# Attention pairs of a nine-block network: sixteen 32x32 score tiles, negated Q, a part of the exponentials straight from PSUM

**Profiler page.** The page is one execution under the profiler, slowest core; times in us unless marked ns, Lnnn a source line. Parts: engine busy times, 40 slices in busy tenths (PEclk is TensorE's granted clock), DMA queues, the critical chain, the costliest instruction groups (busy, mean ns, idle before and its releaser), DMA issues.

```text
span 974.1 us, 20287 instructions
## 1 busy us (share of the span) xinstructions
PE 855.4 (88%) x7590; PEld 584.9 (60%) x7590; DVE 658.8 (68%) x1609; ACT 477.4 (49%) x866; POOL 233.5 (24%) x268
## 2 busy tenths in 40 slices
PE   3889767898897899569979999888699999999998
PEld 2455435565555455444545556555578888888886
DVE  3589845898325588878973555474866777676766
ACT  0355533453211444455545545366566666666665
POOL 4466412543112345905431012120200000000000
PEclk9899999999998999989998999996899999999999
DMA  6200002000001000000010000000000000000001
GB/s 263 87 2 3 2 0 87 3 2 2 1 1 28 17 2 3 2 1 1 3 39 23 0 1 1 1 1 1 18 9 25 24 24 24 24 24 24 24 24 43
DMA packets 8881, 21.09 MB, mean 22 GB/s; under 512 B 1731, under 2 KB 6084, under 8 KB 8422
## 3 DMA queue, kind: packets, MB, share of 16 engines
q1 hardware_dynamic: 7344, 16.28, 5.3%
q10 hardware_dynamic: 1462, 3.76, 1.0%
HBM read 18.98 MB, written 1.05 MB: 21 GB/s over the span
## 4 chain that ended last, share of the span: by engine, by line
PE 73%; DVE 15%; ACT 6%; issue 5%; DMA 1%; ACTq 0%; DVEq 0%; POOL 0%; POOLq 0%
PE PS L1757 9%; PE PS L1759 9%; PE PS L1758 9%; PE PS L1620 5%; PE PS L1597 5%; PE PS L1749 3%; PE PS L1631 3%; PE PS L1732 2%; PE PS L1729 2%; PE PS L1572 2%; PE PS L1640 2%; DVE arena L1142 2%; PE PS L1539 2%; PE PS L1692 2%; PE PS L1570 2%
## 5 line engine op out<-in xcount | busy, mean ns | idle before, releaser
L484 POOL TENSOR_TENSOR arena<-KT,hm 128x1024 f32<-128x1024 f32 x64 | 121.6, 1904 | 145.7 <-PE PS L1605 51.1
L1317 DVE TENSOR_TENSOR arena<-arena,PS 128x512 f32<-128x512 f32 x128 | 88.0, 687 | 79.4 <-ACT arena L798 68.5
L805 ACT ACTIVATE HH<-arena 128x512 fp32r<-128x512 f32 x128 | 81.0, 633 | 99.4 <-DVE arena L1317 99.4
L601 ACT ACTIVATE arena<-PS 128x512 f32<-128x512 f32 x128 | 69.7, 594 | 121.8 <-PE PS L1620 121.8
L1757 PE MATMUL PS<-XH,EH 128*128 128x512 f32 x256 | 100.1, 391 | 0.7 <-DVE arena L1317 0.7
L1758 PE MATMUL PS<-XL,EH 128*128 128x512 f32 x256 | 99.7, 389 | 0.0
L1759 PE MATMUL PS<-XH,EL 128*128 128x512 f32 x256 | 99.6, 389 | 0.0
L1137 DVE TENSOR_REDUCE mx<-PS 128x16 f32<-128x1024 f32 x64 | 78.2, 1223 | 29.5 <-PE PS L1605 12.8
L1310 DVE TENSOR_TENSOR HL<-arena,HH 128x512 fp32r<-128x512 f32 x128 | 87.6, 684 | 0.1
L1620 PE MATMUL PS<-ident,arena 128*128 128x128 f32 x512 | 71.7, 284 | 9.1 <-ACT arena L594 9.1
L1142 DVE TENSOR_TENSOR arena<-PS,mx 128x1024 f32<-128x1024 f32 x64 | 77.6, 1212 | 0.7
(11 more groups left out here) (295 smaller groups left out, 1611.0 us busy)
## 6 DMA issues: line engine op xcount, KB each, us to landing
ctx<-ctx_T_dram SPq DMA_DIRECT2D x12, 512.0 KB, 3.8
EW<-experts_dram SPq DMA_DIRECT2D x32, 192.0 KB, 2.4
W<-pack_dram ACTq DMA_DIRECT2D x1, 2882.0 KB, 14.8
X<-x_dram SPq DMA_DIRECT2D x1, 1024.0 KB, 6.5
arena<-ctx_tok_dram SPq DMA_DIRECT2D x1, 1024.0 KB, 4.9
out_dram<-X SPq DMA_DIRECT2D x4, 256.0 KB, 2.2
W<-pack_dram SPq DMA_DIRECT2D x1, 536.0 KB, 3.9
arena<-mask_qk_dram ACTq DMA_DIRECT2D x1, 512.0 KB
```

The source lines that it names most:

```text
L484: pool.tensor_tensor(Kx[:, par, :, :].rearrange("p b (h k) -> p b h k", k=S), KT64[:, 2 * p:2 * p + 2, :].unsqueeze(2).to_broadcast([P, 2, ...
L805: act.activation(HH[:, g, :], Hf[:, g, :], ACT.Copy).then_inc(hh_sb, 1)
L1317: dve.tensor_tensor(Hf[:, g, :], sG[:, g % 2, :], PS[:, 2 + g % 2, :], ALU.mult).then_inc(hf_sb, 1)
```

**Timings so far.**

| | before |
|---|---|
| time, median of 3 | 976.51 us |
| profiled execution: its own time, span | 975.84 us, 974.1 us |
| busy over the span | PE 855.4 us (88%), DVE 658.8 (68%), ACT 477.4 (49%), POOL 233.5 (24%) |
| granted clock of PE, mean | 0.963 |
| from one pair's maxima to the next, as two starts in mid-block show | L0A 3.83 us, L1A 4.07, L2A 4.24, L2F 3.90 |
| DVE for a pair: maxima, subtraction, reciprocal (means) | 1.223, 1.212, 0.945 us |
| ACT for a pair: copies out of PSUM, exponential (means) | 2 x 0.594, 1.057 us |
| POOL for a pair: spreading K (mean) | 1.904 us |

**Task.**

```python
q, k, v = heads(x @ Wq), heads(ctx @ Wk), heads(ctx @ Wv)     # (32, 16, 64, 8)
s = einsum("bhqd,bhkd->bhqk", q, k) * scale                    # scale 8**-0.5; 128**-0.5 in L2A
s = s + mask                # L0A, L2F causal, L2A a given mask, L1A none
p = exp(s - s.max(-1)); p = p / p.sum(-1)
x = x + merge(einsum("bhqk,bhkd->bhqd", p, v)) @ Wo (+ bo)     # bo in L1A and L2A only
```

**Modification.** Q is scaled by minus the softmax scale as it leaves PSUM, masks are positive, and DVE takes minima. `Kx` has 4 head blocks for each batch instead of 8; the scores of a pair come from sixteen 32x32 tiles with 256 columns each, into the first half of banks 0 to 3, the same for every pair. DVE shifts 12 heads; the other four (bank 3) are exponentiated by ACT directly from PSUM, one instruction of 64 columns for each head, with the minimum as bias (`tail_exps`, between the copies of pair t-1 and the exponential of pair t). The scores of pair p wait for the shift and the tail exponentials of pair p-1. The product of the keep factor and the causal mask is made once (`kc`), and the output bias of L1A and L2A is added to X by POOL ahead of the pairs instead of by a matmul for each pair.

```diff
 L0A, L0F, L1A, L1F, L2A, L2F, L2M, L3A, L3F = range(9)
 ATT = {L0A: 0, L1A: 1, L2A: 2, L2F: 3}
-BIAS = {L0F: 0, L1F: 1, L3A: 2}
+BIAS = {L0F: 0, L1A: 1, L1F: 2, L2A: 3, L3A: 4}
+BROW = {L0F: 0, L1F: 1, L3A: 2, L1A: 3, L2A: 4}
 NU = NPAIR // 2
+NH = 12 * S
+QSCALE = {L0A: -8 ** -0.5, L1A: -8 ** -0.5, L2A: -128 ** -0.5}
 FFN = {L0F: 0, L1F: 1}
 
 NORMS = [1, 1, 1, 1, 1, 1, 1, 1, 1]
...
         CL = ctx2[:, :, :, :, :].rearrange("p r b a s -> p (r b a) s")
         LA = arena[0:16, 0:512].rearrange("p (n d) -> p n d", n=4)
         LB = arena[0:16, 512:1024].rearrange("p (n d) -> p n d", n=4)
-        Kx = arena[:, 0:2048].rearrange("p (r b c) -> p r b c", r=2, b=2)
+        Kx = arena[:, 0:1024].rearrange("p (r b c) -> p r b c", r=2, b=2)
         PR = arena[:, 4096:6144].rearrange("p (r c) -> p r c", r=2)
 
 
...
             pick(sel2f[:, :, :], zero[0:2, 0:P].rearrange("p (b q) -> p b q", b=2), [[-1, 2], [0, S]], 0, 1)
 
             pool.wait_ge(consts, 20)
-            pick(causalf[0:64, :], causalf[0:64, :], [[-1, S]], 0, 1, ALU.is_ge, -1e9)
+            pick(causalf[0:64, :], causalf[0:64, :], [[-1, S]], 0, 1, ALU.is_ge, 1e9)
             pool.wait_ge(consts, 21)
-            pick(causalf[64:128, :], causalf[64:128, :], [[-1, S]], 0, 1, ALU.is_ge, -1e9)
+            pick(causalf[64:128, :], causalf[64:128, :], [[-1, S]], 0, 1, ALU.is_ge, 1e9)
             for h in range(2):
                 pool.memset(Oz[64 * h:64 * h + 64, 16 + 8 * h:24 + 8 * h], 1.0).then_inc(consts, 1)
 
...
                     pool.wait_ge(k_sb, made(k, p))
                     wait(pool, sc_ps, NPAIR * a + p - 1)
-                    if k == L0A:
-                        pool.tensor_scalar(kd[:, par, :], identb[:, :], keep[:, p:p + 1], None, ALU.mult).then_inc(kd_sb, 1)
                     pool.tensor_tensor(Kx[:, par, :, :].rearrange("p b (h k) -> p b h k", k=S),
-                                       KT64[:, 2 * p:2 * p + 2, :].unsqueeze(2).to_broadcast([P, 2, 8, S]),
-                                       hm8[:, :].unsqueeze(1).unsqueeze(3).to_broadcast([P, 2, 8, S]),
+                                       KT64[:, 2 * p:2 * p + 2, :].unsqueeze(2).to_broadcast([P, 2, 4, S]),
+                                       hm4[:, :].unsqueeze(1).unsqueeze(3).to_broadcast([P, 2, 4, S]),
                                        ALU.mult).then_inc(kx_sb, 1)
 
                 pipelined([(-1, spread)])
...
                             rstd_twice(k, g, ve[:, 0, :, :], 0)
                         else:
                             rstd_of(k, g, 0, t)
+                if k in BIAS:
+                    add_bias(k)
                 if k in ATT:
                     pairs(k)
-                if k in BIAS:
-                    add_bias(k)
                 if k == L2M:
                     for g in range(NG):
                         context_rstd(g)
...
             def pairs(k):
                 a = ATT[k]
                 nc_ = 1024
-                scale = {L0A: 8 ** -0.5, L1A: 8 ** -0.5, L2A: 128 ** -0.5, L2F: 8 ** -0.5}[k]
+
+                def tail_exps(p, par):
+                    act.wait_ge(mx_sb, NPAIR * a + p + 1)
+                    wait(act, pt_ps, 2 * (NPAIR * a + p - 1))
+                    for h in range(4):
+                        ins = act.activation(PR[:, par, NH + S * h:NH + S * h + S], PS[:, 3, S * h:S * h + S], ACT.Exp, scale=-1.0,
+                                             bias=mx[:, par, 12 + h:13 + h])
+                    ins.then_inc(tail_sb, 1)
 
                 def exps(p, par):
                     act.wait_ge(sub_sb, NPAIR * a + p + 1)
-                    act.activation(PR[:, par, 0:nc_], PR[:, par, 0:nc_], ACT.Exp, scale=scale).then_inc(exp_sb, 1)
+                    act.activation(PR[:, par, 0:NH], PR[:, par, 0:NH], ACT.Exp, scale=-1.0).then_inc(exp_sb, 1)
 
                 def probs_out(p, par):
                     n = nc_ // P // 2
...
                                        PS[:, 4 + half, 0:n * P].rearrange("p (n q) -> p n q", n=n),
                                        ACT.Copy).then_inc(pt_sb, 1)
 
-                pipelined([(1, probs_out), (0, exps)])
+                pipelined([(1, probs_out), (0, tail_exps), (0, exps)])
 
             def half_root(u, n):
                 act.wait_ge(ss_sb, u + 1)
...
                     act.activation(KT64[:, 4 * u:4 * u + 4, :].rearrange("p b k -> p (b k)"), PS[:, 6, 0:256], ACT.Identity,
                                    scale=col("c_kn")).then_inc(k_sb, 1)
                     act.activation(QT[:, 2 * u:2 * u + 2, :].rearrange("p j q -> p (j q)"), PS[:, 5, 0:256], ACT.Identity,
-                                   scale=col("c_qn")).then_inc(q_sb, 1)
+                                   scale=qns[:, 0:1]).then_inc(q_sb, 1)
 
                 turned_out(0)
                 squares(0)
...
                     act.wait_ge(q_ps, NG * a + g + 1)
                     qdst = QT[:, :, :].rearrange("p (g j) q -> p g (j q)", j=PPG)[:, g]
                     if k == L1A:
-                        act.activation(qdst, PS[:, 0, :], ACT.Identity, bias=col("c_bq")).then_inc(q_sb, 1)
+                        act.activation(qdst, PS[:, 0, :], ACT.Identity, bias=bqs[:, 0:1], scale=QSCALE[k]).then_inc(q_sb, 1)
                     else:
-                        act.activation(qdst, PS[:, 0, :], ACT.Copy).then_inc(q_sb, 1)
+                        act.activation(qdst, PS[:, 0, :], ACT.Copy, scale=QSCALE[k]).then_inc(q_sb, 1)
                 elif k == L0F:
                     for c in range(4):
                         act.wait_ge(h_ps, 5 * g + 2 + c)
...
             settle()
             made(dve.tensor_tensor(hm8[:, :], hm16[:, 0:8], hm16[:, 8:16], ALU.add))
             made(dve.tensor_scalar(keep[:, :], mq_i[:, :], 0.0, None, ALU.is_equal))
-            made(dve.tensor_scalar(mqk[:, :, :], mqk_i[:, :, :], 0.0, -1e20, ALU.is_equal, ALU.mult))
+            made(dve.tensor_scalar(mqk[:, :, :], mqk_i[:, :, :], 0.0, 1e20, ALU.is_equal, ALU.mult))
             made(dve.tensor_scalar(mk[:, :, :], mk_i[:, :, :], 0.0, -1e30, ALU.is_equal, ALU.mult))
             made(dve.tensor_reduce(dB[:, :], mB[:, :, :].rearrange("p c b -> p b c"), AX, ALU.add))
             made(dve.tensor_reduce(dD[:, :], mD[:, :, :].rearrange("p c b -> p (c b)"), AX, ALU.add))
             made(dve.tensor_reduce(dR[:, :], mR[:, :, :].rearrange("p m r -> p r m"), AX, ALU.add))
             settle()
+            made(dve.tensor_tensor(hm4[:, :], hm8[:, 0:4], hm8[:, 4:8], ALU.add))
+            made(dve.tensor_tensor(kc[:, :, :], causalf[:, :].unsqueeze(1).to_broadcast([P, NPAIR, S]),
+                                   keep[:, :].unsqueeze(2).to_broadcast([P, NPAIR, S]), ALU.mult))
+            made(dve.tensor_scalar(bqs[:, :], col("c_bq"), QSCALE[L1A], None, ALU.mult))
+            made(dve.tensor_scalar(qns[:, :], col("c_qn"), -8 ** -0.5, None, ALU.mult))
             made(dve.tensor_scalar(dB[:, :], dB[:, :], -2.0, col("c_scale"), ALU.mult, ALU.mult))
             for n, name in enumerate(("L2_q", "L2_k", "L2_v")):
                 made(dve.tensor_tensor(BD[:, n, :, :], w(name).unsqueeze(1).to_broadcast([P, 16, 8]),
...
             def pairs(k):
                 a = ATT[k]
-                nh, nk = 16, 64
-                nc_ = nh * nk
-                def score_view(par):
-                    return PSf[:, 1024 * par:1024 * par + nc_].rearrange("p (h k) -> p h k", h=nh)
-
-                def maxima(p, par):
+                scores = PS[:, 0:4, 0:256].rearrange("p r (h k) -> p r h k", k=S)
+
+                def minima(p, par):
                     dve.wait_ge(sc_ps, NPAIR * a + p + 1)
-                    dve.tensor_reduce(mx[:, par, 0:nh], score_view(par), AX, ALU.max).then_inc(mx_sb, 1)
+                    dve.tensor_reduce(mx[:, par, :].rearrange("p (r h) -> p r h", r=4), scores, AX, ALU.min).then_inc(mx_sb, 1)
 
                 def shift(p, par):
                     dve.wait_ge(mx_sb, NPAIR * a + p + 1)
                     wait(dve, pt_ps, 2 * (NPAIR * a + p - 1))
-                    dve.tensor_tensor(PR[:, par, 0:nc_].rearrange("p (h k) -> p h k", h=nh), score_view(par),
-                                      mx[:, par, 0:nh].unsqueeze(2).to_broadcast([P, nh, nk]),
+                    dve.tensor_tensor(PR[:, par, 0:NH].rearrange("p (r h k) -> p r h k", r=3, k=S), scores[:, 0:3],
+                                      mx[:, par, 0:12].rearrange("p (r h) -> p r h", r=3).unsqueeze(3).to_broadcast([P, 3, 4, S]),
                                       ALU.subtract).then_inc(sub_sb, 1)
 
                 def reciprocals(p, par):
...
                         dve.wait_ge(zr_sb, p // PPG + 1)
                         dve.tensor_tensor(Zr[:, p, 32:D], Zr[:, p, 32:D], o[:, 32:D], ALU.add).then_inc(x_ready, 1)
                     else:
+                        if k in BIAS:
+                            dve.wait_ge(bias_sb, NG * BIAS[k] + p // PPG + 1)
```

(68 more changed lines are left out.)

**Outcome.** Change in run time: +4.3%.

The changed kernel takes 1020.58 us (median of 4 runs, 1014.13 to 1028.23) against 978.35 us before (4 runs); the ratio is 1.0432, 95% interval 1.0339 to 1.0525. It is slower by 42 us. The four runs of the changed kernel differ with the granted clock of TensorE: 1014.13 and 1016.11 us at 0.966 and 0.963, 1025.05 and 1028.23 us at 0.950 and 0.945. The profiled one is the longest of them, 1028.23 us, with a span of 1026.5 us.

What follows compares the result with a forecast made beforehand. It took a new loop of waits through PE, DVE and ACT's small exponentials to bound each pair at 4.7 us (4.2 in L1A), adding 36 us over four blocks, other effects about cancelling: 1016 us, 80% range 990 to 1045.

Steps and rivals of the forecast that it cites:

- a ring that the change closes: Scores, mask, values, sums, transposes, last copy, small exponentials, back to scores: 4.7 us a pair with handoffs, 4.2 in L1A.
- mask 0.54: Masking of a pair's scores, in the loop of waits: 0.54 us a pair, absent in L1A.
- values and sums 0.58 + 0.44: PE's matmuls for values and sums, in the loop of waits: 0.58 plus 0.44 us a pair.
- The sixteen score tiles: Scores of a pair on PE: about 0.6 us, near the 0.58 of 32 small matmuls, instead of 1.02.
- 1.02 + 0.59: PE's transposes at 1.02 us and ACT's last copy at 0.59 us, in the loop of waits.
- The tail: Four small exponentials on ACT before the next scores: estimated 0.2 us each in a run, 0.8 together.
- all handoffs: Passing between engines round the loop of waits, included without its own figure in the 4.7 us a pair.
- the sum said 36: Added time in the four attention blocks, 16 pairs each: 14 + 13 + 7 + 2 = 36 us more.
- the pace before: Time a pair took before the change: 3.83 us in L0A, 3.90 in L2F, 4.24 in L2A, 4.07 in L1A.
- a shorter filling of the pipeline: Gain expected to be about cancelled by building the combined mask and adding the bias ahead of the pairs.
- The way to the other side: Exponentials 0.1 us each, score tiles under 0.5: loop about 3.8 us, kernel near 965; faster by over 1% had chance 0.12.
- a slightly lower clock: PE, idle for longer, may be granted a slightly lower clock; no size given.

**Why the prediction was right.**

**The main cause.** The forecast was 1016 us; the median is 1020.58. The measured outcome comes from a ring that the change closes: the transposes of pair t, their copies out of PSUM, the tail of pair t+1 (the four small exponentials that ScalarE takes straight from PSUM), which stands behind these copies in ScalarE's order, and the scores of pair t+2, which wait for the tail because there is only one score buffer. With the four exponentials moved ahead of the copies, and nothing else changed, the kernel took 954.83 us instead of 1020.58: 2% faster than the kernel before, where the change as made is 4% slower. In the profiled runs the four attention blocks alone took 231.4 us instead of 296.2.

**The ring, step by step.** The prediction summed this ring to 4.7 us where there is a mask and 4.2 where there is none (L1A); the chains show 5.02 and 4.48. The terms that it took from durations before held: mask 0.54, values and sums 0.58 + 0.44. Three were too small. The sixteen score tiles take 0.73 us, not 0.6: they are not near the 0.58 of 32 other small matmuls. From the start of the transposes to the end of the second copy it is 1.77 us, not 1.02 + 0.59, because the two copies run behind each other once half of the transposes are done: 0.60, then 0.40 and 0.59 with 0.18 of handoffs. The tail takes 0.83 instead of 0.8, and from the tail to the scores pass 0.14 us, about what the prediction had left for all handoffs.

**What the blocks lost.** They took 60.8 us more where the sum said 36. Most of the gap is the ring: counted from first to last minima of each block, 15 spacings of 4.7 us (4.2 in L1A) make 274.5 us, and the four blocks took 296.2, so 21.7 us. Part of that is the first rounds of a block, which took up to 5.91 us at a lower clock. The other 5 us are the pace before, which the prediction took from single spacings, 3.83, 4.07, 4.24 and 3.90 us: 240.6 us, against 235.4 measured. The first spacing of a block is only 2.4 us, since two buffers let two pairs start. In L2A 4.24 is indeed the pace once the pipeline is full; but in L1A 4.07 was one of the longer ones, among others of 3.6 to 4.0, and the mean of the block was 57.72 / 15 = 3.85 us. So L1A lost 10.5 us where 2 were forecast, 5.3 of the difference for the longer ring and 3.3 for the pace before.

**What hid that.** The closeness of the total is partly luck. The prediction let what the bias and mask work ahead of the pairs costs cancel what a shorter filling of the pipeline gives back, and left nothing for the stretches between the blocks. In fact these became 16.7 us shorter, and filling a block longer: its second pair comes after 3.8 to 4.8 us instead of 2.4. And 976.5 + 36 is 1012.5: the last 3.5 us up to 1016 have no term of their own.

Half of the 16.7 us has a place in the trace. Before, POOL's first two spreadings of K, 1.9 us each, fall together with the normalisation of the next group on DVE, and the four small instructions of that group take 4.30, 4.39 and 4.47 us in the three places; in the changed kernel, where POOL adds the bias first or spreads half as much, they take 1.34, 1.34 and 1.97: 8.5 us less. That the stretches become shorter goes with the change: they take 197.0 to 198.9 us in the changed kernel and in its two faster variants, 200.7 and 206.6 in the two with added work, but 217.2 in the kernel before with a single score buffer. Which part of the change does it wasn't tried by itself, and the other half is open.

Last, the unchanged code after the fourth block took 7.9 us longer in the profiled run, at a granted clock of 0.94 instead of 0.96. It took 484 to 486 us in the three kernels with the long ring and 476 to 477 in the four others, one trace each; whether that is the change's doing or chance is open. The profiled run is the changed kernel's slowest, 7.7 us above the median.

**The rivals.** The loss of the second score buffer is a real cost but not this one: with its scores held back to one buffer the kernel before took 997.55 us, 21 more. There large tiles of 1.09 us stand between DVE's subtraction and its next maxima, and the rounds take 4.36 us; with the small ones of 0.73 us and the same full subtraction they take 4.00. With the small tiles and the single buffer, but all heads shifted by DVE, the kernel took 965.31 us, faster than before by 1.1%, though its four blocks, taken alone, were 5.5 us slower than before. Nor are the 256 small exponentials dear in themselves: they save DVE a quarter of its shift and, in the right place, make the kernel 10 us faster than without them. DVE's total work doesn't set the pace of the changed kernel either: a further reciprocal of 0.87 us a pair on DVE left the rounds at 5.02 us. The way to the other side that the prediction named, that this ring closes in 3.8 us because the small exponentials take 0.1 us each and the score tiles under 0.5, didn't come: they took 0.21 and 0.73. The 3.85 us seen with the exponentials moved are another ring, over DVE's minima and shift.

**The clock.** The prediction expected that PE, idle for longer, may be granted a slightly lower clock, and gave this no term of its own. In the blocks the mean clock was 0.92 to 0.98, where it had been 0.97 to 1.00. But the rounds of the full pipeline, with PE idle 1.49 us in each, ran at 1.00; the fall lies in the first three rounds of a block, and with the exponentials moved, where PE idled only 0.31 us a round, the block means were hardly higher, 0.91 to 0.97. How much such a term can be was seen when the exponentials on the ring were doubled: with PE idle 2.46 us a round the mean clock of the blocks fell to 0.71 to 0.82, and the kernel lost 116 us where the added work is 52.

The Trainium skill, Perfetto Trace Analysis, section Identifying Performance Opportunities, says that a gap that repeats on the engine which should be saturated can mean that there isn't room in SBUF or PSUM for the next tile. Here PE shows such a gap, 1.49 us a round, and the single score buffer is one of the two things behind it; but the order on ScalarE decided, since the gap shrank to 0.31 us with the buffer still single.

**What to carry to other kernels.**

When work moves to an engine that is idle half the time, follow its instruction order: what stands ahead of the moved piece, what that waits for, and who waits for the moved piece. If the answer closes a ring, sum the ring and compare it with the busiest engine; if it is longer, look first for another place in the order, which here was worth 66 us, before giving the work back. For the pace before, take the mean over a whole block and not the distance of two neighbours.

**What the runs showed of the hardware.**

An instruction of DVE can be held up for nearly as long as one of POOL runs. In the kernel before, where POOL spreads K (L484, two instructions) while DVE normalises (L911, four instructions of 128x128):

```profile
304.07 4.39 DVE L911 TENSOR_SCALAR arena<-X,mv,rstd 128x128 f32<-128x128 f32 x4 [2.76 <-PE PS L1368]
...
304.36 3.76 POOL L484 TENSOR_TENSOR arena<-KT,hm 128x1024 f32<-128x1024 f32 x2 [2.69 <-ACT KT L734]
```

and the durations of those DVE instructions (min/median/max ns):

```profile
L911 DVE TENSOR_SCALAR arena<-X,mv,rstd x80: 312/341/2016, 25.3 to 703.8; 128x128 f32<-128x128 f32 x56, 128x128 f32 x24
```

The median is 341 ns and the longest 2016: 1675 ns more, a little less than one spreading of 1904 ns. POOL's two spreadings take 3.76 us, no longer than elsewhere. In the changed kernel, where POOL adds the bias at this point, the same place reads:

```profile
324.63 1.34 DVE L927 TENSOR_SCALAR arena<-X,mv,rstd 128x128 f32<-128x128 f32 x4 [1.12 <-PE PS L1385]
```

The Trainium skill, Advanced Engine Details and Errata, section VectorE Performance Modes, says that the second SBUF port of the vector engine is shared with GpSimd, so that instructions of GpSimd and vector instructions in a two-port mode block each other. The trace agrees in what it can show, a hold of DVE of nearly one POOL instruction's length; which port it was, no run here shows. The maxima and the subtraction, which read PSUM, kept their durations beside the same spreading in the kernel before (1.21 to 1.23 and 1.20 to 1.23 us over all 64 pairs).

Four exponentials of 64 columns from PSUM with a bias column take 0.83 us in a row on the chain, 0.21 us each, though each is recorded with 330 ns: they overlap, and the mean of one is not what a row of them costs. The Trainium skill, ScalarE: Activation LUTs, section Rules for kernel authors, gives about 0.3 us for each activation with a bias pointer plus 0.83 ns an element; an estimate by that is 0.35 us for 64 columns, which fits the 330 ns of one. Simply taken four times it would be 1.4 us, where the trace has 0.83.
